# Edge sort on 128 partitions with 175 unrolled scatters and 216 columns by TensorE; VectorE's constants in PSUM; the first attention's fold inside the first gather round

**Profiler page.** How to read it: one execution, slowest core, us unless ns; L and a number is a source line. 1 busy time by engine, 2 the same in 40 slices (tenths; PEclk the granted TensorE clock), 3 DMA queues, 4 the chain that set the end, 5 groups by cost and what they waited for, 6 DMA issues and landing times. The chain is left out here.

```text
span 2777.5 us, 41729 instructions
## 1 busy us (share of the span) xinstructions
PE 1931.9 (70%) x9944; PEld 1521.9 (55%) x9944; DVE 1532.7 (55%) x3535; ACT 932.0 (34%) x2277; POOL 1787.6 (64%) x1606
## 2 busy tenths in 40 slices
PE   0677776787777779559918877676766507999960
PEld 0455563444444358559916754444444407999960
DVE  7755553555555632336666556666666504666642
ACT  0222220000000013236633345555555305666630
POOL 0588883777777730178851147777777077888866
PEclk9988876777777879579968989988898558999985
DMA  8000002333333330146620023333334045666644
GB/s 303 18 2 2 2 2 64 105 104 105 105 105 105 105 49 0 63 158 239 235 55 10 29 64 107 109 107 109 107 109 101 6 125 188 239 238 239 238 136 120
DMA packets 135107, 298.94 MB, mean 108 GB/s; under 512 B 46286, under 2 KB 85665, under 8 KB 122406
## 3 DMA queue, kind: packets, MB, share of 16 engines
q0 software_dynamic: 65536, 130.82, 18.4%
q1 hardware_dynamic: 49888, 147.55, 14.8%
q10 hardware_dynamic: 19650, 20.21, 2.1%
HBM read 251.82 MB, written 46.27 MB: 107 GB/s over the span
## 5 line engine op out<-in xcount | busy, mean ns | idle before, releaser
L805 PE MATMUL p_part<-edge_rows,one_hot 128*125 128x256 f32 x1664 | 620.9, 490 | 303.5 <-DVE one_hot L693 131.2
L805 PEld LDWEIGHTS p_part<-edge_rows,one_hot 128*125 128x125 f32 x1664 | 323.9, 227 | 562.9 <-DVE one_hot L693 216.7
L637 POOL DMA_INDIRECT edge_rows<-xn_d,gather_idx x416 | 394.0, 947 | 163.1 <-issue 124.6
L637 POOL DMA_INDIRECT edge_rows<-xj_d,gather_idx x416 | 394.2, 947 | 136.5 <-issue 115.7
L1260 POOL TENSOR_TENSOR w_lo_e<-w_raw_early,w_hi_e 128x512 fp32r<-128x512 f32 x288 | 367.4, 1297 | 53.1 <-ACT w_hi_e L1214 51.3
L343 POOL DMA_INDIRECT edges_d<-scatter_rec,scatter_idx x200 | 292.7, 1464 | 146.3 <-issue 138.2
L740 DVE TENSOR_TENSOR node_sums<-node_sums,p_part 125x256 f32 x416 | 174.8, 420 | 196.2 <-PE p_part L805 192.8
L532 PE MATMUL p_sorted<-hot_tile,hot_row 125*128 125x416 f32 x800 | 220.7, 433 | 86.3 <-ACT hot_tile L369 61.5
L532 PEld LDWEIGHTS p_sorted<-hot_tile,hot_row 125*128 125x128 f32 x800 | 182.1, 238 | 127.5 <-ACT hot_tile L369 70.5
L1295 DVE CAST h_hi_e<-p_H_e 128x512 fp32r<-128x512 f32 x192 | 132.7, 691 | 189.1 <-ACT p_H_e L1231 189.0
L657 ACT ACTIVATE att<-a_rows,edge_rows 128x125 f32 x416 | 160.4, 397 | 211.2 <-DMA edge_rows<-xj_d,gather_idx 209.8
(11 more groups left out here) (304 smaller groups left out, 3922.4 us busy)
## 6 DMA issues: line engine op xcount, KB each, us to landing
w_raw_early<-in_f_w SPq DMA_DIRECT2D x74, 1024.0 KB, 7.2
w_raw_e<-in_f_w SPq DMA_DIRECT2D x24, 1024.0 KB, 5.4
rows_e<-rows_d SPq DMA_DIRECT2D x50, 256.0 KB, 4.4
rows_d<-zero_rows SPq DMA_DIRECT2D x24, 512.0 KB, 9.7
y_d<-out_rows_e ACTq DMA_DIRECT2D x48, 256.0 KB, 8.3
edge_rows<-xn_d,gather_idx POOLq DMA_INDIRECT x416, 2.7
edge_rows<-xj_d,gather_idx POOLq DMA_INDIRECT x416, 2.8
bias_down_e<-in_f_b SPq DMA_DIRECT2D x48, 128.0 KB, 6.3
```

The source lines that it names most:

```text
L637: g.indirect_dma_start(out=rows[:, s, :], out_offset=None, in_=table, in_offset=bass.IndirectOffsetOnAxis(ap=idx[:, s // QT, s % QT:s % QT ...
L805: nc.tensor.matmul(part[s % 4][0:P, 0:D], hot[:, s, :], rows[:, s, 0:D], start=True, stop=True).then_inc(summed, 1)
```

**Timings so far.**

| what | us |
|---|---|
| median of the runs | 2778.78 |
| the profiled execution: its own time, and the span of its trace | 2779.33, 2777.5 |
| sort loop, from the first scatter to the end of the last Gram matmul | 87.12 to 447.05 |
| in it (stretch 87.5 to 447.0): POOL busy, PE busy, DVE busy, ACT busy | 292.3, 273.2, 203.9, 93.2 |
| in it: mean granted TensorE clock, share of full speed | 0.82 |
| one scatter, busy on POOL: shortest, median, longest | 1.18, 1.19, 3.39 |
| one gather of layer 0 on POOL, busy, and the gap ahead of the next | 0.95, 0.30 |
| fold and read-back, 447.0 to 482.0: PE busy, DVE busy, POOL busy | 22.2, 11.1, 0.0 |

**Task.**

```python
xn = layernorm(x)
# layer 0, edges: agg[src] += xn[dst] * edge_weight ; h = xn + agg ; relu(h @ W1 + b1) @ W2 + b2
messages = x[col] * edge_weight[:, None]
agg = jax.ops.segment_sum(messages, row, num_segments=N)
...
# layer 0, attention: a 32 x 32 matrix for each of 8 heads, summed over all the nodes
p_attn = jnp.einsum('bhnd,bhne->bhde', k, v) / seq_len
out = jnp.einsum('bhnd,bhde->bhne', q, p_attn)
...
x = x + L0_gnn(xn) + L0_mix(xn)
x = x + L0_ffn(layernorm(x))
# layer 1 has the same shape, with a gate on each message and a top-2 mixture
```

**Patch.** The edges are padded to 128 partitions by 391 columns. 175 columns are scattered by 175 unrolled indirect DMAs straight from the records, with no staging, no wait between them; 216 are placed by TensorE in 24 rounds of nine, with nine buffers in place of four. ScalarE makes two tile matrices of every three. VectorE reads the counting row for its one-hots from PSUM (`pc`) where it read it from SBUF. Normed rows are stored by DMAs of SyncE. The four fold steps become `fold_step`, called between the tiles of gather round 0 of layer 0, and the node tiles of the attention move one gather round back. Cut to its core:

```diff
-EC = E // P
+EC = -(-E // 128)
 F0 = 512
...
+PR = T - 1
+NP = EC - PC * PR
 BIG = 3.4028234663852886e38
 XJW = 264
...
+        src_i, dst_i, w_e, src_f, bin_f, tmp, high, neg_high = (early[:, i * EC:(i + 1) * EC] for i in range(8))
+        src_i, dst_i = src_i.bitcast(I32), dst_i.bitcast(I32)
+        away = [early[:, 8 * EC + i * ET:8 * EC + (i + 1) * ET] for i in range(2)]
+        rec = early[:, 3 * PK - 4 * EC:3 * PK].rearrange("p (e c) -> p e c", c=4)
+        w_high = sb("w_high", [128, EC], F32R)
+        spare = k.acc_all[:, :, :].rearrange("p t c -> p (t c)")
+        run = spare[:, 0:2 * EC].rearrange("p (t e) -> p t e", e=EC)
+        mask = spare[:, 2 * EC:].bitcast(U16)[:, 0:T * EC].rearrange("p (t e) -> p t e", e=EC)
+        pos = sb("edge_pos", [128, NP], I32)
...
-                one_ahead(sp, *stage_free)
-                with sp.Fori(0, T) as r:
-                    for h in range(2):
-                        sp.wait_ge(scattered[h], r * 16 * SH + 16 * SH)
-                        sp.sem_inc(stage_free[h], 1)
-
+                def keep(t, done):
+                    one = bass.ds(t, 1)
+                    sp.wait_ge(xs_ready, done)
+                    sp.dma_start(k.xn_d[bass.ds(t * P, P), :], xs[:, 0:D]).then_inc(xs_out, 16)
+                    sp.dma_start(k.xn[:, one, :], xs[:, 0:D].unsqueeze(1)).then_inc(xs_out, 16)
+                    sp.dma_start(k.acc[:, one, :], xs[:, 0:D].unsqueeze(1)).then_inc(xs_out, 16)
+                    sp.wait_ge(xs_out, done * 48)
+                    sp.sem_inc(xs_free, 1)
+
+                one_ahead(sp, xs_free)
+                keep(T - 1, 1)
+                with sp.Fori(0, PR) as r:
+                    keep(r, r + 2)
+
+                sp.wait_ge(scattered, 16 * NP)
                 sp.dma_start(k.edges[:, :, :].rearrange("p t c -> p (t c)"),
                              k.edges_d.rearrange("(p t) c -> p (t c)", p=128)).then_inc(reload, 16)
                 sp.wait_ge(reload, 16)
...
                 g.wait_ge(prefilled, 16)
-                with g.Fori(0, T) as r:
-                    for h in range(2):
-                        g.wait_ge(staged[h], r * 2 + 2)
-                        g.sem_inc(begun, 1)
-                        for j in range(SH):
-                            g.indirect_dma_start(
-                                out=k.edges_d,
-                                out_offset=bass.IndirectOffsetOnAxis(ap=idx_st[:, h, j:j + 1], axis=0),
-                                in_=rec_st[:, h, j, :], in_offset=None).then_inc(scattered[h], 16)
+                g.wait_ge(idx_ready, 1)
+                for j in range(NP):
+                    g.indirect_dma_start(
+                        out=k.edges_d, out_offset=bass.IndirectOffsetOnAxis(ap=pos[:, j:j + 1], axis=0),
+                        in_=rec[:, j, :], in_offset=None).then_inc(scattered, 16)
...
-
-                        j, n = BY_SCALAR[h], EC_R - 2 * SH
-                        s.wait_ge(hot_act, 1 + r * 2 + h)
-                        s.activation(away[:, :], tix[0:P, 0:ET], ACT.Abs, bias=neg_high[:, bass.ds(r * EC_R + 2 * SH + j, 1)])\
-                            .then_inc(abs_made, 1)
-                        s.wait_ge(placed, r * n + j + 1)
-                        s.wait_ge(abs_made, r * 2 + h + 1)
-                        s.activation(hot_t[j % HS][:, :], away[:, :], ACT.Relu, bias=k.ones[0:P, 0:1], scale=-1.0)\
-                            .then_inc(hot_act, 1)
-                    s.wait_ge(xs_ready, r + 1)
-                    for rows in (k.xn, k.acc):
-                        s.activation(rows[:, bass.ds(r, 1), :], xs[:, 0:D].unsqueeze(1), ACT.Copy).then_inc(kept, 1)
-
-                s.wait_ge(kept, 1 + 2 * T)
-                s.dma_start(k.xn_d.rearrange("(t p) c -> p t c", p=P), k.xn[:, :, :]).then_inc(xn_out, 16)
+                s.wait_ge(neg_ready, 1)
+                one_ahead(s, hot_act)
+                with s.Fori(0, PR) as r:
+                    for i in range(PC // 3):
+                        made = r * 2 * (PC // 3) + 2 * i
+                        s.wait_ge(hot_act, 1 + made)
+                        for m in range(2):
+                            col = bass.ds(r * PC + NP + 3 * i + m, 1)
+                            s.activation(away[m], tix[:, 0:ET], ACT.Abs, bias=neg_high[:, col]).then_inc(abs_made, 1)
+                        for m in range(2):
+                            s.wait_ge(abs_made, made + m + 1)
+                            s.wait_ge(placed, r * PC + 3 * i + m + 1)
+                            s.activation(hot_t[3 * i + m], away[m], ACT.Relu, bias=k.ones[:, 0:1], scale=-1.0)\
+                                .then_inc(hot_act, 1)
...
                         take(b - 1)
+                    if b == 4:
+                        v.wait_ge(bin_mm, 1)
+                        ch.link(v.tensor_copy(ends_at[:, :], pc[0:T - 1, 64:65]))
+                        v.tensor_scalar(ended[:, :], tix[0:T - 1, :], ends_at[:, 0:1], None, ALU.is_ge)\
+                            .then_inc(bin_steps, 1)
+                    if b == 12:
+                        v.wait_ge(bin_mm, 2)
+                        ch.link(v.tensor_copy(k.tile_bin[:, :], pc[0:1, 0:ETP]))
+                        ch.mark(v.tensor_copy(pc[:, 0:ET], tix[:, 0:ET]))
                 take(T - 1)
...
+                v.tensor_scalar(neg_high[:, :], high[:, :], -1.0, None, ALU.mult).then_inc(neg_ready, 1)
 
                 v.wait_ge(x_in, 16)
                 for t in range(T):
@@ -442,67 +445,60 @@
...
-
-                ln.mark(v.memset(KV[:, :, :], 0.0))
+
+                def hot_row(r, j):
+                    col = bass.ds(r * PC + NP + j, 1)
+                    v.wait_ge(placed, r * PC + j + 1)
+                    v.scalar_tensor_tensor(hot_p[j][:, :, :], pc[:, 0:128].unsqueeze(1).broadcast_to([128, 4, 128]),
+                                           tmp[:, col], rec[:, col, :].rearrange("p a c -> p (a c)").unsqueeze(2)
+                                           .broadcast_to([128, 4, 128]), ALU.is_equal, ALU.mult).then_inc(hot_made, 1)
+
+                def hot_tile(r, j):
+                    col = bass.ds(r * PC + NP + j, 1)
+                    v.wait_ge(placed, r * PC + j + 1)
+                    v.tensor_scalar(hot_t[j], pc[:, 0:ET], high[:, col], None, ALU.is_equal).then_inc(hot_made, 1)
+
+                ln.join()
+                ch.join()
+                normed(T - 1, 1)
+                with v.Fori(0, PR) as r:
+                    for i in range(PC // 3):
+                        if i == 1:
+                            normed(r, r + 2)
+                        hot_row(r, 3 * i)
+                        hot_row(r, 3 * i + 1)
+                        hot_tile(r, 3 * i + 2)
+                        hot_row(r, 3 * i + 2)
+
+                f = k.fold
                 v.wait_ge(gram_done, 1)
+                ln.mark(v.memset(f.KV[:, :, :], 0.0))
+                ln.mark(v.memset(f.nconst, float(N)))
                 for i in range(KD):
-                    v.tensor_copy(G[:, i, :], pg[i][:, 0:D + 1]).then_inc(mix_copied, 1)
-                v.tensor_copy(srow[:, :], psr[0:1, 0:D]).then_inc(mix_copied, 1)
-                v.wait_ge(mixed, 1)
-                for i in range(KD):
...
 
                 v.wait_ge(reload, 16)
-                for i in range(4):
+                for i in (0, 2, 3):
                     value = k.edges[:, 0:ET, i]
                     ln.mark(v.tensor_tensor(value, value, pS[i][:, 0:ET], ALU.add))
+                ln.mark(v.scalar_tensor_tensor(k.edges[:, 0:ET, 1], k.edges[:, 0:ET, 1], -1.0, pS[1][:, 0:ET],
+                                               ALU.add, ALU.add))
                 ln.join()
-                ln.mark(v.tensor_scalar(k.edges[:, 0:ET, 1], k.edges[:, 0:ET, 1], -1.0, None, ALU.add))
                 ln.link(v.tensor_tensor(k.edges[:, 0:ET, 2], k.edges[:, 0:ET, 2], k.edges[:, 0:ET, 3], ALU.add))
...
+                def gram(made):
+                    pe.wait_ge(xs_ready, made)
+                    for i in range(KD):
+                        nc.tensor.matmul(pg[i][:, 0:D + 1], xs[:, i * 128:(i + 1) * 128], xs[:, :], start=False, stop=False)
+                    nc.tensor.matmul(psr[0:1, 0:D], k.ones[0:P, 0:1], xs[:, 0:D], start=False, stop=False)                        .then_inc(gram_step, 1)
+
                 edge(True, False)
-                with pe.Fori(0, T) as r:
-                    n = EC_R - 2 * SH
-                    for j in range(n):
-                        pe.wait_ge(hot_made, r * (2 * n - 2) + 2 * j + 2 - sum(c <= j for c in BY_SCALAR))
-                        if j in BY_SCALAR:
-                            pe.wait_ge(hot_act, 1 + r * 2 + BY_SCALAR.index(j) + 1)
-                        for i in range(4):
-                            last = nc.tensor.matmul(pS[i][:, 0:ET], hot_p[j % HS][:, i, :], hot_t[j % HS][:, :],
+                gram(1)
+                with pe.Fori(0, PR) as r:
```

(206 more changed lines are left out.)

95 lines of the change are left out of this document (31 added, 64 removed).

**Estimate beforehand.** PE was to end the sort loop last, near 380 us, or together with GpSimd; 7 us more put the first gather near 387 instead of 482.1, gaining 95; less 3 charged, 92 us gave 2687 us, between 2660 and 2718.

**After the run.** New time over old: 0.9383, so faster.

| | before | after |
|---|---|---|
| median of four runs, us | 2778.44 | 2606.55 (2604.75 to 2607.82) |
| the profiled execution's own time and its span, us | 2779.33, 2777.5 | 2607.62, 2605.5 |
| first scatter starts | 87.1 | 71.7 |
| last scatter starts | 444.3 | 298.2 |
| last Gram matmul ends | 447.05 | 294.7 |

The ratio is 0.9383 (95% interval 0.9372 to 0.9395): 171.9 us less. The first gather starts 171.6 us earlier, so the whole gain lies ahead of it. Three stretches make it up: scatters start 15.4 us earlier; from the first scatter's start to the last's it is 226.5 us instead of 357.2, which is 130.7 less; from the last scatter's start to the first gather it is 12.3 us instead of 37.8, which is 25.5 less. Behind the first gather little moves: layer 0's gathers take 522.3 us (519.4 before), the stretch to layer 1's gathers 625.3 (628.4 before).

A forecast was written before the change was run, and what follows sets the result against it.

The forecast's parts named there:

- the binding engine before: Sort loop of the kernel before: bound by GpSimd, whose scatters take 234.0 of 280 us, 1.77 us a scatter.
- the early start: Start of the sort loop: scatters can start at 76 us, when the places are known, in place of 87.1.
- the gain from the fold: Between sort loop and first gather: 29 of 35 us pass before the edges are added, because the fold comes first.
- PE's price: Sort loop: 864 matmuls at 0.284 us plus 1.6 us of Gram matmuls a round; 24 rounds take 284 us.
- GpSimd's floor: Sort loop: 175 scatters at 1.49 us each at the least, from 76 us, so GpSimd ends no earlier than 337 us.
- Contention: Sort loop: VectorE's SBUF stream seems to stretch scatters, median 1.19 us against mean 1.47; reading PSUM may end that.
- its charge: Gather round with the fold's 22 us of PE work: GpSimd bounds it at 20 us, PE falls behind; 3 us charged.
- The 7 us between the loop's end and the first gather: After the sort loop: copies, edge sums and first indices take 7 us more; first gather near 387 us.
- The rival: Sort loop: unwaited scatters fill the queue, 3.39 us each plus 0.30, ending at 722 us; kernel about 3030; slower 0.03.

**Why the prediction was wrong.**

The prediction was 2687 us, between 2660 and 2718; it came out at 2606.55. The direction, the binding engine before, the early start and the gain from the fold were right. Two rates of the sort loop were mis-sized, PE's and GpSimd's, and both had to be faster for the time that was measured.

**The main cause of the measured outcome** is that the sort loop ran at GpSimd's pace and a scatter with its gap went from 1.795 to 1.302 us, with 25 scatters fewer, while PE's share got fast enough to stay beneath it: 130.7 of 171.9 us lie between the first and the last scatter. Two things set the pace. Reading VectorE's counting rows from PSUM, alone in the kernel before, took the mean scatter from 1.46 to 1.19 us and the kernel from 2777.8 to 2716.5 us; taken back from the kernel after, it costs 41.7 us. And 128 lanes in place of 125 take the scatter from 1.19 to 0.97 us: cut back to 125 lanes in the kernel after, it takes 1.187 us and the kernel 2650.4, 43.8 us more. Worked out in this order, the 130.7 us are about 60 for PSUM (199 x 0.303), 37 for 25 scatters fewer at 1.49 us, and 33 for the lanes (174 x 0.19, pauses counted in).

**The step that failed: PE's price.** The prediction took 0.284 us a matmul, the busy time of the kernel before over its count, got rounds of nine columns of 11.8 us, and let PE end last, near 380 us. PE ended at 294.7 us, with rounds of 8.5 us and 0.197 us a matmul. So the rest of the sum was built on the wrong engine: GpSimd ended last, at 299.2 us.

The old price was that of a starved PE, in two ways. PE was idle in a quarter of that loop and was granted 0.82 of its clock in the mean, a mean of two levels. Two stretches of the kernel before show them, for the matmuls that place edges alone (length, busy us of PE, PEld and DVE with counts, granted clock, DMA share, GB/s):

```profile
232.04:252.50 20.46, 10.71 (x47) 7.89 (x46) 0.00 (x0) 1.00 0.07 2
252.52:259.33 6.81, 6.02 (x17) 5.19 (x17) 0.00 (x0) 0.50 0.09 2
```

That is 0.228 us a matmul at the full clock, 2.4 GHz, and 0.354 at half of it, 1.2 GHz. Over the 280 us from which the price was taken, the 375 matmuls begun at the full clock took 0.233 us each and the 257 at half the clock 0.372. So of the 0.087 us by which the price was too high, about 0.051 are the clock. The other 0.036 are the waiting itself: in an unbroken run at the full clock matmuls start 0.19 us apart (0.35 at half), but the last one ahead of a wait has nothing to overlap with and shows its whole 0.35 us, so that a column of four alone takes about 3 x 0.19 + 0.35 = 0.92 us, 0.23 each (an estimate). With three one-hot buffers in place of nine in the new kernel, at a grant of 1.00 but with waits left, a matmul took 0.219 us. All this could be read ahead of the run: the median matmul lasted 353 ns in the kernel before (352 after) but the mean 443 (354 after), and the 0.19 us lay in the same trace.

The less PE idled in its loop, the more it was granted: busy 273 of 360 us at a mean grant of 0.82 before, 241 of 294 us at 0.93 with the PSUM part alone, 222 of 226 us at 1.00 with three buffers, 204 of 204.5 us at 1.00 after. The Trainium skill says, in TensorE: Matmul & The Clock Gate, section What's actually happening, that the array gets the full clock when it has been kept busy, and half of it otherwise. The trace agrees: its rows have these two levels, and the mean moves that way from kernel to kernel.

What fed PE is settled in part. Nine buffers instead of three are worth 21 us of PE's loop and 15.9 us of the kernel, but with three the clock is 1.00 too. In the kernel before, PE waited mostly for a tile of ScalarE (54 of 76 us of idle time), and ScalarE made it behind the staging, which waits for scatters to land. With the PSUM part alone, the staging kept, that wait fell to 11 us of 46, and VectorE's row was what PE waited for. After the change there is no staging, and ScalarE makes two tiles of three instead of one of four. This second part is needed too, by an estimate: nine rows and seven tiles would take VectorE 9 x 0.742 + 7 x 0.641 = 11.2 us a round, more than the 8.5 measured. No run put the staging or the old share of tiles back alone, so what each of them is worth is argued, not shown.

**The second rate: GpSimd's floor.** The prediction bounded a scatter by 1.19 us, the median of the kernel before (its shortest was 1.18), so that GpSimd could not end before 76 + 175 x 1.49 = 337 us. It ended at 299.2. The hint was in the same trace: gathers of 128 lanes took 0.95 us on the same engine. With this floor right and PE's price kept, the prediction would not have moved, since PE ended last in it; with PE's price right and this floor kept, its range for GpSimd, 337 to 386 us, would have put the kernel between 2644 and 2693 us (an estimate by its own sum), still 37 us or more too slow. The new kernel with 125 lanes, which has that floor, took 2650.4 us.

**Contention: right, and stated as a guess.** That VectorE's reads from SBUF stretch a scatter was in the sum only as a range from 1.49 to 1.77 us. It is shown from both sides: reading PSUM instead, put in alone, shortens the mean scatter from 1.46 to 1.19 us; taken back alone, it lengthens it from 0.97 to 1.20. With only the two-input hot row back in SBUF the mean is 1.08 us (one run), with the one-input tile as well 1.20; the tile alone was not run. The Trainium skill, in SBUF — State Buffer, section Who interferes with whom, says that VectorE and GpSimd share a pair of ports, that VectorE takes it in its two-port modes, and its reading half with two SBUF inputs, and that an instruction with at most one SBUF input outside those modes does not contend. The runs agree with the rule, in the mean of 0.97 against 1.20 us; they show that the place of the input decides, not which port it goes through.

**The fold: right, its charge by luck.** The four steps of matmuls that fold the attention's weights were to free the 29 us ahead of the edge sums, at a charge of 3 us. Put back ahead of the gathers in the new kernel they cost 31.3 us. The 3 us came, but not for the reason given: the gathers of layer 0 take 522.3 us instead of 519.4 with or without the fold in them (522.9 with it ahead), because each takes about 7 ns longer. The 7 us between the loop's end and the first gather were 11.3, since with GpSimd last the read-back is no longer covered by PE; with three buffers, where PE did end last, they were 7.4.

**The early start** was right: 76 us predicted, 71.7 measured, the rest being edges that arrived sooner (VectorE's first instruction starts at 9.24 us instead of 14.22). **The rival**, that scatters without waits between them would fill the queue and take 3.39 us each, did not occur: the longest was 1.22 us, and all 175 had landed 1.2 us after the last had left GpSimd, when the read-back that waits for them was issued.

**What to carry to other kernels.**

Don't price PE's work by busy time over count in a loop where PE starves: look at the granted clock and at how far apart matmuls start in an unbroken run (here 0.19 us, where busy time over count gave 0.284), and take the price at the feeding that the new loop will have. Where GpSimd issues indirect DMAs beside a busy VectorE, compare the mean issue with the shortest: here the gap was 1.46 against 1.18 us, and reading one of VectorE's inputs from PSUM closed it, for 61 us. Compare also the same kind of DMA at other lane counts in the trace: a scatter of 125 lanes was 0.22 us dearer than one of 128, not cheaper.

**What the runs showed of the hardware that was not expected.**

- An indirect scatter of 125 lanes takes GpSimd 1.18 us at the shortest, one of 128 lanes 0.96 us, in the same unrolled code. The Trainium skill, in DMA: Bandwidth & Descriptors, section Why a DMA increments its semaphore by 16 and not by 1, says that a DMA is spread over the largest number of engines, up to 16, that divides the outer sizes of both its sides, with some direct copies excepted. By that rule an estimate is 5 engines for 125 lanes and 16 for 128. No run here shows the number of engines, or whether that is what makes GpSimd's part longer.
- The scatter by a loop with staged indices and the unrolled one with fixed addresses cost the same: 1.187 us in the median at 125 lanes, and 0.30 us between two.
- Unrolled scatters have rare pauses of 2.3 to 4.9 us, always at the same place: behind the 113th in each of the five kernels with 128-lane scatters, and behind every 39th, four in all, in the one with 125 lanes. The looped scatters with the PSUM part alone have none. Their cause is open.
- A gather of layer 0 takes 0.953 to 0.957 us in the median in the kernels with 128-lane scatters and 0.946 us in the three with 125-lane ones, the kernel before among them. That is 3 us over 416 gathers; the cause is open.
